# Expert counts of a slot in another PSUM bank, the down product before them, scatters after the lo half of x

### Which function is being tuned?

```python
out = attn @ v
out = out @ o_proj                      # causal attention, keys of 256
x = x + (out + residual)
# second half, on y = layernorm(x)
shared = (silu(y @ Wg) * (y @ Wu)) @ shared_down_w.T       # shared expert, 704 wide
shared = shared * sigmoid(y @ shared_gate_w.T)
probs = softmax(y @ gate_w.T)                              # 8 experts
routing_weights, selected_experts = top_k(probs, 2)
for e in range(E):                                         # experts, 176 wide
    w_e = where(selected_experts == e, routing_weights, 0.0).sum(-1)
    h = silu_and_mul(y @ w13[e].T) @ w2[e].T
    combined = combined + w_e[:, None] * h
x = x + shared + combined
```

### What was edited?

The counts of `prefix` go to `g_banks[1]`, the bank of the odd units, except for the last pair, which keeps `t_banks[0]`. The down product and the transposes of p no longer wait for `prefix_read`; unit 1 does instead. In a slot TensorE issues the first half of the down product, the transposes of p where j < 2, the second half, and then `prefix`. On VectorE `route_c` moves from the slot's start to a place behind both halves of the shared sum. On GpSimd `x_lo` comes before `scatter`.

```diff
--- before.py
+++ after.py
@@ -240,6 +240,11 @@
 
         return t_banks[1][:, t * D:(t + 1) * D] if j < 2 else t_banks[t][:, 0:D]
 
+    def prefix_out(b, j):
+
+        at_end = isinstance(b, int) and b == B and j == 1
+        return (t_banks[0] if at_end else g_banks[1])[:, 0:2 * NE]
+
     def slots(e, slot):
 
         for j in range(SLOTS):
@@ -454,8 +459,6 @@
 
                 wait(pe, "pTlo_done", chunks_before(b, j, 0) if not isinstance(b, int) or b < B
                      else chunks_before(B, 0, 0))
-                if j >= 2 and t == 0:
-                    wait(pe, "prefix_read", p + 1)
                 if j < 2:
                     wait(pe, "xs_done", 2 * p)
                 for k in range(UNITS - 1):
@@ -498,7 +501,6 @@
                 if a == 0:
                     if j >= 2:
                         wait(pe, "xs_done", g - 2)
-                    wait(pe, "prefix_read", b * SLOTS + j - 1)
                 wait(pe, "pTlo_done", chunks_before(b, j, a))
                 for c0, c1 in chunks_of(j, a):
                     for kb in range(c0, c1):
@@ -527,9 +529,11 @@
                 p = b * SLOTS + j - 2
                 wait(pe, "mask_done", p + 1)
 
-                wait(pe, "pTlo_done", chunks_before(*((B, 0) if b == B else (b, j)), 0) if isinstance(b, int)
-                     else chunks_before(b, j, 0))
-                dst = t_banks[0][:, 0:2 * NE]
+                if isinstance(b, int) and (b, j) == (B, 1):
+                    wait(pe, "pTlo_done", chunks_before(B, 0, 0))
+                else:
+                    wait(pe, "h_done", UNITS * (p + 1))
+                dst = prefix_out(b, j)
                 pe.matmul(dst, upper[:, :], mk[:, :, :].rearrange("p t e -> p (t e)"), start=True, stop=False)
                 pe.matmul(dst, ones[:, :], cum[:, j % 2, 0:2, :].rearrange("p t e -> p (t e)"),
                           start=False, stop=True).then_inc(sem("prefix_done"), 1)
@@ -552,6 +556,8 @@
                 p = b * SLOTS + j - 1
                 wait(pe, "yT_done", p + 1)
                 wait(pe, "h_done", UNITS * p + u - 1)
+                if u == 1:
+                    wait(pe, "prefix_read", p)
                 g = g_banks[u % 2]
                 for i in range(1 if u == UNITS - 1 else 2):
                     for k in range(KD):
@@ -612,12 +618,12 @@
                 if not last:
                     qk(b, j, 0)
                 if behind2:
-                    prefix(b, j)
                     down(b, j, 0)
                 if not last and j < 2:
                     transpose_p(b, j, 0)
                 if behind2:
                     down(b, j, 1)
+                    prefix(b, j)
                 if behind:
                     transpose_y(b, j)
                 if not last:
@@ -1170,7 +1176,7 @@
                 p = b * SLOTS + j - 2
                 par = j % 2
                 wait(dve, "prefix_done", p + 1)
-                tt(dd[:, :, :], t_banks[0][:, 0:2 * NE].rearrange("p (t e) -> p t e", t=2), eoff[:, :, :], ALU.add
+                tt(dd[:, :, :], prefix_out(b, j).rearrange("p (t e) -> p t e", t=2), eoff[:, :, :], ALU.add
                    ).then_inc(sem("prefix_read"), 1)
                 wait(dve, "prefix_read", p + 1)
                 link, c = chained(dve, "rc_steps", 2, p)
@@ -1229,13 +1235,9 @@
                 s = b * SLOTS + j
                 behind, behind2 = (not isinstance(s, int) or s >= n for n in (1, 2))
                 v_lo(b, j - 1)
-                if behind2 and j >= 2:
-                    route_c(b, j)
                 if behind:
                     y_norm(b, j)
                 row_max(b, j, 0)
-                if behind2 and j < 2:
-                    route_c(b, j)
                 ffn_turn(s, 3, 4)
                 if behind2 and j >= 2:
                     shared_sum(b, j, 0)
@@ -1246,6 +1248,7 @@
                     if j < 2:
                         shared_sum(b, j, 0)
                     shared_sum(b, j, 1)
+                    route_c(b, j)
                 if behind:
                     y_rows(b, j)
                 if j >= 2:
@@ -1349,11 +1352,11 @@
             def final_slot():
 
                 y_norm(B, 0)
-                route_c(B, 0)
                 v_lo(B, -1)
                 y_rows(B, 0)
                 shared_sum(B, 0, 0)
                 shared_sum(B, 0, 1)
+                route_c(B, 0)
                 route_a(B, 0)
                 unit_a(B, 0, 0)
                 route_b(B, 0, 0, 1)
@@ -1548,9 +1551,9 @@
                 if behind:
                     y_pow(b, j)
                     y_lo(b, j)
+                x_lo(b, j)
                 if behind2:
                     scatter(b, j)
-                x_lo(b, j)
                 if behind:
                     for u in range(UNITS - 2):
                         h_lo(b, j, u)
```

### Where does the old version spend its time?

One profiled execution on the slowest core, in us unless ns is written; L12 is line 12 of the kernel. 1 busy time (PEld: TensorE's weight loads), 2 busy tenths in 40 slices (PEclk: granted clock), 3 DMA queues, 4 the chain that ended last, 5 costly groups with the idle time before them and its releaser, 6 DMA issues.

```text
span 707.8 us, 16413 instructions
## 1 busy us (share of the span) xinstructions
PE 586.6 (83%) x4573; PEld 553.9 (78%) x4574; DVE 502.3 (71%) x1706; ACT 293.5 (41%) x696; POOL 310.1 (44%) x435
## 2 busy tenths in 40 slices
PE   4778989889999789999789999856998999999400
PEld 3667989789999789899789899855888888888400
DVE  5668787788787688796678887765656556555387
ACT  3444544435444345445254445431544444444100
POOL 7124443445443435544445534373354455454400
PEclk9889999999999999999999999985999999999855
DMA  7502130101101101101012102033344444444499
GB/s 231 166 30 77 47 100 16 61 3 60 61 12 50 50 15 61 61 1 61 18 46 61 60 1 88 16 102 109 101 142 141 141 140 135 126 124 135 145 343 317
DMA packets 52554, 64.65 MB, mean 91 GB/s; under 512 B 5896, under 2 KB 47496, under 8 KB 52360
## 3 DMA queue, kind: packets, MB, share of 16 engines
q1 hardware_dynamic: 41608, 41.75, 20.2%
q0 software_dynamic: 6528, 17.87, 7.0%
q10 hardware_dynamic: 4352, 4.20, 1.7%
HBM read 35.44 MB, written 29.41 MB: 92 GB/s over the span
## 4 chain that ended last, share of the span: by engine, by line
PE 41%; DVE 18%; issue 17%; DMA 9%; POOL 7%; ACT 3%; SPq 3%; DVEq 1%; POOLq 0%; ACTq 0%
PE bank L224 19%; PE probsT L224 11%; PE scores L224 4%; DMA exp_tab<-eo,rows 3%; DMA rows<-row_tab 3%; POOL row_tab L1533 3%; DMA cx<-exp_tab 2%; POOL hT L1519 2%; PE scores L669 2%; PE probsT L505 2%; DVE acc L1462 1%; DVE h L1203 1%; SPq L400 1%; POOL xT L1497 1%; PE bank L688 1%
## 5 line engine op out<-in xcount | busy, mean ns | idle before, releaser
L224 PE MATMUL bank<-yT,wG 128*128 128x256 f32 x1056 | 136.2, 284 | 0.6 <-DVE h L1203 0.4
L224 PEld LDWEIGHTS bank<-yT,wG 128*128 128x128 f32 x1056 | 128.8, 190 | 2.1 <-DVE h L1203 1.7
L1519 POOL TENSOR_TENSOR hT<-h,hT 128x256 fp32r<-128x256 f32 x80 | 59.6, 745 | 109.5 <-ACT hT L837 109.5
L224 PE MATMUL probsT<-wE,rT 128*128 x432 | 84.4, 332 | 5.5 <-issue 5.1
L1619 POOL DMA_INDIRECT exp_tab<-eo,rows x72 | 70.9, 984 | 31.9 <-issue 28.8
L224 PE MATMUL probsT<-wS,hT 128*128 128x256 f32 x480 | 71.0, 306 | 14.6 <-DVE dd L1173 10.1
L224 PEld LDWEIGHTS probsT<-wS,hT 128*128 128x128 f32 x480 | 65.9, 213 | 15.8 <-issue 12.3
L224 PEld LDWEIGHTS probsT<-wE,rT 128*128 128x128 f32 x432 | 70.5, 193 | 7.4 <-issue 7.4
L1533 POOL DMA_INDIRECT row_tab<-y,di x64 | 66.0, 1032 | 18.3 <-issue 18.1
L224 PE MATMUL scores<-xT,qT 128*128 128x512 f32 (+2 forms) x288 | 62.3, 361 | 8.3 <-issue 8.3
L224 PE MATMUL bank<-w2s,ehT 88*128 x432 | 68.8, 295 | 0.0
(11 more groups left out here) (167 smaller groups left out, 1134.1 us busy)
## 6 DMA issues: line engine op xcount, KB each, us to landing
rows<-row_tab SPq DMA_DIRECT2D x72, 128.5 KB, 2.1
cx<-exp_tab SPq DMA_DIRECT2D x32, 256.0 KB, 4.8
x_in<-x SPq DMA_DIRECT2D x18, 256.0 KB, 3.5
xs_tab<-x SPq DMA_DIRECT2D x16, 256.0 KB, 2.2
acc<-xs_tab SPq DMA_DIRECT2D x16, 256.0 KB
out<-acc ACTq DMA_DIRECT2D x16, 256.0 KB, 5.1
stage<-w SPq DMA_DIRECT2D x8, 352.0 KB, 3.3
stage<-wgu SPq DMA_DIRECT2D x4, 352.0 KB, 5.8
```

The source lines that it names most:

```text
L224: ins = pe.matmul(dst, lhs(a), rhs(b), start=first and n == 0, stop=last and n == 2)
L1519: pool.tensor_tensor(hT[:, 1, u, :], h32[:, u % 2, :], hT[:, 0, u, :].bitcast(f32), ALU.subtract).then_inc(sem("hlo_done"), 1)
```

### What were the times without the change?

| what | before |
|---|---|
| time, median of three (lowest to highest) | 712.77 us (710.43 to 712.91) |
| profiled execution: its own time | 709.52 us |
| profiled execution: span | 707.8 us |
| TensorE (PE) busy | 586.6 us, 83% |
| VectorE (DVE) busy | 502.3 us, 71% |
| GpSimd (POOL) busy | 310.1 us, 44% |
| ScalarE (ACT) busy | 293.5 us, 41% |
| granted TensorE clock, mean | 0.935 of full |
| chain that ended last | PE 41%, DVE 18%, issue 17%, DMA 9%, POOL 7% |

### What was predicted before the run?

The prediction took TensorE to set the pace of a slot up to about 480 us, standing still only at a few waits. It summed 712.8 - 8.1 (counts wait) + 1.0 (scatters) = 705.7 us, range 700.5 to 711.5.

### Did it help?

The kernel now needs 0.58% less time.

| | before | after |
|---|---|---|
| median over all runs (lowest to highest) | 712.98 us (710.43 to 718.51) | 709.47 us (706.05 to 712.38) |
| ratio after / before, 95% interval | | 0.9942 (0.9927 to 0.9957) |
| span of the profiled execution | 707.8 us | 704.6 us |

By the ratio the kernel is 0.58% faster, about 4.1 us of 713; the two medians lie 3.5 us apart. The page of the kernel after, parts 1 and 4, shows busy times that hardly differ; what changed is who waits.

What follows compares the result with a forecast made beforehand.

Steps and rivals of the forecast that it cites:

- The down product's wait for the counts: Slots j >= 2, TensorE: 10.1 us booked over eight waits; seven, 6.6 us, return nearly whole, with the longest 8.1 us.
- the longest wait, 3.5 us in the first batch: TensorE's longest wait for the counts: an estimated 1.5 of 3.5 us returns, as the late VectorE also holds up y.
- The wait for the mask: Down product on TensorE: 8.2 us stay, since it also waits for VectorE's last lo half of h, made just after.
- GpSimd's later scatters: Scatters, about 5.3 us, after the lo half of x exceed 4.31 us idle by some 0.4 us; 1 us taken off.
- strongest opposing case: Late lo halves of h hold up VectorE in eight short slots, 2 us each, 16 us: about 720 us; slower 0.10.

### Why was the prediction right, and where its steps were not?

The forecast was 705.7 us, a gain of 7.1 us; measured were 709.47 us, 0.58% or about 4.1 us below the kernel before. Direction and range held. The size was nearly double. That the sum came so near in its largest term was luck: the step behind that term was wrong.

**Main cause of the outcome.** In the slots j >= 2 VectorE's queue, not TensorE's wait, set the pace. The change takes the arithmetic on the counts, about 0.95 us, from the head of that queue to behind the shared sum, so that the norm of y, the row maximum, the norm of x and the shared sum all come earlier, and with them the transposes of p. From VectorE's lo half of v to these transposes it was 6.21 us before and 5.44 us after in a slot j = 3. In the profiled executions the eight slots j >= 2 gave back 7.9 us (238.8 to 230.9). In the six later slots j < 2 GpSimd's new order took 3.1 us of that away (150.5 to 153.6). The new bank gains nothing by itself, but the move needs it: before, the down product of these slots waited until the counts were read, and the shared sum needs the down product, so that the counts' arithmetic could not stand behind the sum.

**The down product's wait for the counts is the cost, and comes back when it is removed (10.1 us booked, 8.1 us expected back).** This step failed, and it is luck that 8.1 us is close to the 7.9 us that came. With the bank and the waits alone changed, the wait was gone, the slots j >= 2 of the later batches kept their length (80.5 and 95.8 us over three batches, 80.5 and 95.5 before), and the kernel took 1.0024 times as long (1.0007 to 1.0042). The prediction followed TensorE as far as the transposes of y and found those ready in time; the transposes of p behind them then waited for VectorE's shared sum instead, 0.57 us in a slot j = 3, and in a slot j = 2 the wait of 0.99 us turned into 0.31 us before the transposes of y and 0.65 us before those of p. The slots show the mismatch too: in the slot j = 3 shown in the traces the wait was 0.36 us and the slot shrank by 0.8 us, in the slot j = 2 it was 0.99 us and 0.53 us came back.

**Of the longest wait, 3.5 us in the first batch, only 1.5 us come back, because the late VectorE holds up y as well.** The mechanism was right: in that slot TensorE now waits 1.8 us for the lo half of y, which GpSimd makes from VectorE's norm. The slot shrank by 0.87 us. The next one, with a wait of 2.5 us, gave 2.29 us.

**The wait for the mask stays, since the last lo half of h comes right behind it.** Right: the down product of a slot j = 1 began 0.2 us behind that lo half before and after. TensorE's idle time in front of it even grew, from 1.36 us before (0.95 for the mask and 0.41 for that lo half) to 2.09 us after in the slot of the third batch; this is where the loss of the slot j = 0 shows on TensorE (25.11 to 25.84 us).

**GpSimd's later scatters cost 1 us in all.** This is the term that was mis-sized. The six later slots j < 2 grew by 3.1 us together (150.5 to 153.6). The prediction sized it from one slot j = 2, where it put the shift at 0.4 us. (Its rows alone, 5.3 us of scatters in 4.31 us of idle time, would give 1.0 us; they don't show that the lo half of x also starts 0.5 us sooner.) With GpSimd's swap alone that shift was 0.3 us and such slots kept their length, but this said little about the short slots j < 2: there the first lo halves of h came up to 2.3 us later in the slot. In j = 0 VectorE waited 0.97 us for one of them; in j = 1 it didn't wait, but a small operation beside one took 0.67 us in place of 0.17. The prediction's strongest opposing case, late lo halves of h that hold up VectorE by some 2 us in each short slot, named this, but at 2 us a slot where it was 0.5. With GpSimd's swap alone the kernel was slower, 1.0083 (1.0056 to 1.0110), and only the slots j < 2 had grown in the later batches. With the new orders kept to the slots j >= 2 the loss was gone and the kernel took 706.33 us, 0.9910 (0.9888 to 0.9932).

**What no step spoke of.** The swap on GpSimd is needed where the counts' arithmetic is late. With the whole change but the old order on GpSimd the kernel was slower than before, 1.0037 (1.0016 to 1.0058): the scatters wait for that arithmetic, the lo half of x behind them then ran beside the routing, and a VectorE operation of 0.17 us took 1.33 us.

The sum of the profiled executions closes: -7.9 us in the slots j >= 2, +3.8 us in the slots j < 2 (0.7 of it in the first batch's two, where nothing is scattered yet), +0.95 us behind the slots, together -3.1 us, as the spans have it (707.8 and 704.6 us). The 0.95 us rest on one execution of each kernel, and this part of the kernel varied from 253.2 to 257.0 us among the seven profiled; whether the change has a share in it stays open.

### What carries over to other kernels?

A wait in the trace is worth its time only if nothing else ends just after it: follow the next instructions of the waiting engine and ask what each would wait for if it came sooner. Here the next hold, the shared sum on VectorE, ended at the same moment, so moving work off the head of VectorE's queue paid, and removing TensorE's wait was worth only the move that it allowed. And size a reordering in each kind of slot apart: what the long slots hide, the short ones show.

### What did the runs show of the hardware?

A VectorE operation with two SBUF inputs that begins beside a large GpSimd tensor operation can last as long as that one: 1.33 us in place of 0.17 beside 1.31 us of GpSimd's lo half of x. It happens in the kernel before as well, where a product of the counts took 1.13 us beside GpSimd's 1.12 us lo half of y. In the kernel after, a small product of the routing took 0.66 to 0.67 us in the slots j = 1 of the later batches, in place of 0.17, beside a lo half of h of 0.75 us. The issue of an indirect transfer on GpSimd did this far less: of the 31 such small operations (128x16) that began beside one in the kernel after up to 480 us, 28 took 0.17 to 0.18 us and three about 0.6 us.
